# Two places for half of the down weights, a first norm with statistics made ahead, and routing in pieces

### What does this kernel compute?

```python
x = x + attn(layernorm(x), w_aq, w_ak, w_av, w_ao)

def ffn(x):                      # x = layernorm(x)
    sg = einsum('td,sdh->tsh', xf, sw1); su = einsum('td,sdh->tsh', xf, sw3)
    shared_out = einsum('tsh,shd->td', silu(sg) * su, sw2)
    rw, sel = top_k(xf @ router_w.T + experts_bias, 2)
    cw = (one_hot(sel, 8) * softmax(rw)[..., None]).sum(axis=1)
    g = einsum('td,edh->teh', xf, w1); u = einsum('td,edh->teh', xf, w3)
    moe_out = einsum('te,teh,ehd->td', cw, silu(g) * u, w2)
    return moe_out + shared_out
x = x + ffn(layernorm(x))
```

### What was edited?

Three edits stand in one diff. The gathers of the down weights for row groups 8 to 15 (`pool_g2h`) go to one of two places, by whether the sparse block is even or odd; the second place is the attention output's buffer `ot`. They are issued up to a block earlier, ahead of the first half's, and their indices skip where a block has the expert of the block two before. The first norm's statistics are made three tiles ahead of V's copies, in four buffers each instead of two, and of the four conversions issued in that stage one moves to the shared blocks. The routing is cut into pieces placed between the feed-forward's VectorE work (top two in block 8, packing in 9, slots and block tables in 10), the ranking matmuls move up within block 9, and the 32 scatters are issued eight a block from block 10 on, the token gathers one block later. The arithmetic of the routing is the same; below only the heads of the pieces are shown, but for the indices.

```diff
@@ -103,9 +103,9 @@
     bias_rep = sb("bias_rep", 8, F32)
-    stat = sb("stat", 2 * 12, F32)
-    mv = sb("mv", 2 * 2, F32)
-    lnp = sb("lnp", 2 * 3, F32)
+    stat = sb("stat", 4 * 12, F32)
+    mv = sb("mv", 4 * 2, F32)
+    lnp = sb("lnp", 4 * 3, F32)
     mxs = sb("mxs", 8, F32)
@@ -140,6 +140,14 @@
     w2_s = w2v[:, 0:16384]
+    w2_o = ot[:, 0:8192]
+
+    def w2_at(b, hc):
+        return w2_s if b < 0 or hc < 8 or b % 2 else w2_o[:, 0:8192]
+
+    def w2_off(b, hc):
+        return hc * 1024 if b < 0 or hc < 8 or b % 2 else (hc - 8) * 1024
+
 
@@ -203,7 +211,9 @@
     l13 = [sem(f"l13_{i}") for i in range(2)]
-    l2 = [sem(f"l2_{i}") for i in range(8)]
+    l2 = [sem(f"l2_{i}") for i in range(4)]
+    l2e = [sem(f"l2e_{i}") for i in range(4)]
+    l2o = [sem(f"l2o_{i}") for i in range(4)]
     ld_xg = [sem(f"ld_xg{i}") for i in range(2)]
@@ -254,7 +264,8 @@
     RT_SEL = 15
-    RT_IDX = 53
+    RT_SLOT = 36
+    RT_IDX = 58
 
@@ -298,11 +309,11 @@
     def pool_ln(e, g):
-        p = lnp[:, (g % 2) * 3:(g % 2) * 3 + 3]
-        m = mv[:, (g % 2) * 2:(g % 2) * 2 + 2]
+        p = lnp[:, (g % 4) * 3:(g % 4) * 3 + 3]
+        m = mv[:, (g % 4) * 2:(g % 4) * 2 + 2]
         e.wait_ge(ln_ag, g + 1)
-        if g >= 2:
-            e.wait_ge(xn_act, g - 1)
+        if g >= 4:
+            e.wait_ge(xn_act, g - 3)
         e.tensor_scalar_add(p[:, 0:1], m[:, 1:2], EPS).then_inc(ln_pl, 1)
@@ -367,6 +378,16 @@
                              in_offset=bass.IndirectOffsetOnAxis(ap=idx2[:, 8 * b + j:8 * b + j + 1], axis=0),
                              bounds_check=lim, oob_is_err=False).then_inc(l2[j], 16)
 
+    def pool_g2h(e, lim, b, j):
+        if b == 0:
+            e.wait_ge(wo_pe, 32)
+        else:
+            e.wait_ge(w2f_pe, 8 * (NSH + b - 2) + j + 1)
+        o = w2_off(b, 2 * j)
+        e.indirect_dma_start(out=w2_at(b, 2 * j)[:, o:o + 2048], out_offset=None, in_=w2_d[0:NE * 1024, :],
+                             in_offset=bass.IndirectOffsetOnAxis(ap=idx2[:, 8 * b + j:8 * b + j + 1], axis=0),
+                             bounds_check=lim, oob_is_err=False).then_inc((l2e, l2o)[b % 2][j - 4], 16)
+
     def pool_xg(e, lim, b):
         if b >= 2:
             e.wait_ge(xt_pe, b - 1)
@@ -389,7 +410,7 @@
             pool_ln(e, g)
-            if g % 4 == 3:
+            if g in (7, 11, 15):
                 pool_precast(e, npc)
@@ -425,16 +446,16 @@
             if npc < NE * 4:
                 pool_precast(e, npc)
                 npc += 1
-            if n == 11:
+            if n == 10:
                 e.wait_ge(init_d, 48)
-                e.wait_ge(rt, RT_IDX)
-                for tt in range(NTT):
-                    for k in range(2):
-                        e.indirect_dma_start(
-                            out=tb_d, out_offset=bass.IndirectOffsetOnAxis(ap=slot_i[:, 2 * tt + k:2 * tt + k + 1], axis=0),
-                            in_=pk[:, (2 * tt + k) * 2:(2 * tt + k) * 2 + 2], in_offset=None,
-                            bounds_check=lims, oob_is_err=True).then_inc(sc_tb, 16)
-            if n == 13:
+                e.wait_ge(rt, RT_SLOT)
+            if 10 <= n < 14:
+                for i in range(8 * (n - 10), 8 * (n - 9)):
+                    e.indirect_dma_start(
+                        out=tb_d, out_offset=bass.IndirectOffsetOnAxis(ap=slot_i[:, i:i + 1], axis=0),
+                        in_=pk[:, 2 * i:2 * i + 2], in_offset=None,
+                        bounds_check=lims, oob_is_err=True).then_inc(sc_tb, 16)
+            if n == 14:
                 e.wait_ge(ld_tb, 16)
                 e.wait_ge(st_xn[0], 128)
                 e.wait_ge(st_xn[1], 128)
@@ -442,29 +463,30 @@
                 pool_xg(e, limt, 0)
                 pool_xg(e, limt, 1)
             if n == NSH - 1:
+                e.wait_ge(rt, RT_IDX)
                 e.wait_ge(precast, 16 * NE * 4)
                 pool_g13(e, lim13, 0, 0)
+                for j in range(4, 8):
+                    pool_g2h(e, lim2, 0, j)
                 pool_g13(e, lim13, 0, 1)
         for n in range(NSH, NBLK):
             b = n - NSH
             e.wait_ge(a_pe, 4 * n + 1)
-            if b > 0:
-                pool_g2(e, lim2, b - 1, 6)
-                pool_g2(e, lim2, b - 1, 7)
+            if 0 < b < NB:
+                pool_g2h(e, lim2, b, 6)
+                pool_g2h(e, lim2, b, 7)
             if b + 1 < NB:
                 pool_g13(e, lim13, b + 1, 0)
-            for j in range(3):
+            for j in range(4):
                 pool_g2(e, lim2, b, j)
             pool_acc(e, limt, n - 1)
             e.wait_ge(a_pe, 4 * n + 3)
             if b + 2 < NB:
                 pool_xg(e, limt, b + 2)
-            for j in range(3, 6):
-                pool_g2(e, lim2, b, j)
             if b + 1 < NB:
                 pool_g13(e, lim13, b + 1, 1)
-        pool_g2(e, lim2, NB - 1, 6)
-        pool_g2(e, lim2, NB - 1, 7)
+                pool_g2h(e, lim2, b + 1, 4)
+                pool_g2h(e, lim2, b + 1, 5)
         pool_acc(e, limt, NBLK - 1)
 
     def pe_proj(e, r, k0, k1):
@@ -608,11 +630,13 @@
                     e.wait_ge(ls2[hc // 2], 16)
+                elif hc < 8:
+                    e.wait_ge(l2[hc // 2], 16 * (n - NSH + 1))
                 else:
-                    e.wait_ge(l2[hc // 2], 16 * (n - NSH + 1))
+                    e.wait_ge((l2e, l2o)[(n - NSH) % 2][hc // 2 - 4], 16 * ((n - NSH) // 2 + 1))
             for hf in range(2):
-                w = hc * 1024 + hf * 512
-                mm = e.matmul(ps[6 + hf], eoT[n % 2][:, hc * 128:(hc + 1) * 128], w2_s[:, w:w + 512],
+                w = w2_off(n - NSH, hc) + hf * 512
+                mm = e.matmul(ps[6 + hf], eoT[n % 2][:, hc * 128:(hc + 1) * 128], w2_at(n - NSH, hc)[:, w:w + 512],
                               start=hc == 0, stop=hc == 15)
@@ -718,6 +742,8 @@
                 pe_xt(e, n + 1 - NSH)
+            if n == 9:
+                pe_rank(e)
             pe_a(e, n, 2)
@@ -729,23 +755,21 @@
                 pe_lt(e, 2 * n + 2)
-            if n == 9:
-                pe_rank(e)
         pe_t(e, NBLK - 1, 3)
...
     def dve_stats(e, g):
-        st = stat[:, (g % 2) * 12:(g % 2) * 12 + 12]
+        st = stat[:, (g % 4) * 12:(g % 4) * 12 + 12]
         if g < NTT:
...
             e.wait_ge(x2_dve, 2 * (g - NTT) + 2)
-        if g >= 2:
-            e.wait_ge(ln_pl, 3 * (g - 1))
+        if g >= 4:
+            e.wait_ge(ln_pl, 3 * (g - 3))
         e.bn_stats(st[:, 0:6], xs_of(g)[:, 0:512]).then_inc(ln_st, 1)
...
         e.wait_ge(ln_st, 2 * g + 2)
-        e.bn_aggr(mv[:, (g % 2) * 2:(g % 2) * 2 + 2], st).then_inc(ln_ag, 1)
+        e.bn_aggr(mv[:, (g % 4) * 2:(g % 4) * 2 + 2], st).then_inc(ln_ag, 1)
 
@@ -840,80 +864,82 @@
-    def dve_route1(e):
...
-    def dve_route2(e):
...
+    def dve_route_top(e, rnd, k):
...
+    def dve_route_hot(e, rnd, k):
...
+    def dve_route_pack(e):
...
+    def dve_route_cum(e):
...
+    def dve_route_slot(e):
...
+    def dve_route_blk(e):
...
@@ -923,32 +949,41 @@
...
+    def dve_route_idx(e):
+        k = RT_SLOT + 9
         e.wait_ge(rt, k)
         e.memset(sk[:, 0:1], 0.0).then_inc(rt, 1)
         e.tensor_tensor(sk[:, 1:NB], ea[:, 1:NB], ea[:, 0:NB - 1], ALU.is_equal).then_inc(rt, 1)
         k += 2
-        for idx, pc, w in ((idx13, pcol13, 2), (idx2, pcol2, 8)):
+        idx13v = idx13[:, :].rearrange("p (b c) -> p b c", c=2)
+        idx2v = idx2[:, :].rearrange("p (b c) -> p b c", c=8)
+        for part, (dst, pc, w, m) in enumerate(((idx13v, pcol13, 2, 256.0), (idx2v[:, :, 0:4], pcol2[:, 0:4], 4, 1024.0),
+                                                (idx2v[:, :, 4:8], pcol2[:, 4:8], 4, 1024.0))):
+            if part == 2:
+                e.wait_ge(rt, k)
+                e.memset(sk[:, 0:2], 0.0).then_inc(rt, 1)
+                e.tensor_tensor(sk[:, 2:NB], ea[:, 2:NB], ea[:, 0:NB - 2], ALU.is_equal).then_inc(rt, 1)
+                k += 2
             e.wait_ge(rt, k)
-            e.tensor_scalar_mul(eb2, ea, 128.0 * w).then_inc(rt, 1)
+            e.tensor_scalar_mul(eb2, ea, m).then_inc(rt, 1)
             e.wait_ge(rt, k + 1)
             e.scalar_tensor_tensor(eb2, sk, float(SKIP), eb2, ALU.mult, ALU.add).then_inc(rt, 1)
             e.wait_ge(rt, k + 2)
-            e.tensor_tensor(idx[:, :].rearrange("p (b c) -> p b c", c=w),
-                            eb2.rearrange("p (b o) -> p b o", o=1).broadcast_to([128, NB, w]),
+            e.tensor_tensor(dst, eb2.rearrange("p (b o) -> p b o", o=1).broadcast_to([128, NB, w]),
                             pc.rearrange("p (o c) -> p o c", o=1).broadcast_to([128, NB, w]), ALU.add).then_inc(rt, 1)
             k += 3
         assert k == RT_IDX, k
 
     def dve_prog(e):
-        for tt in range(NTT + 1):
-            if tt < NTT:
-                dve_stats(e, tt)
-            if tt > 0:
-                v = tt - 1
-                e.wait_ge(v_pe, 2 * v + 1)
-                e.tensor_copy(va[:, v, 0:4, 0:128],
```

(89 more changed lines are left out.)

### What did one profiled run look like?

How to read it: one execution, slowest core, us unless ns; L and a number is a source line. 1 busy time by engine, 2 the same in 40 slices (tenths; PEclk the granted TensorE clock), 3 DMA queues, 4 the chain that set the end, 5 groups by cost and what they waited for, 6 DMA issues and landing times.

```text
span 2053.2 us, 30250 instructions; the slowest of 8 cores (1982.2 to 2053.2 us)
## 1 busy us (share of the span) xinstructions
PE 1751.0 (85%) x9704; PEld 839.3 (41%) x9704; DVE 496.6 (24%) x1012; ACT 508.7 (25%) x784; POOL 765.8 (37%) x827
## 2 busy tenths in 40 slices
PE   3556888888677999985978989898989889997997
PEld 1222444444333444441434434343444444443443
DVE  1222344443222332320211212121211112121221
ACT  1222566666421222110111111111111111111111
POOL 1114444545100111024024535454544445453553
PEclk9889999999988999997989989999999999998999
DMA  9964999788999999993185484848284857448122
GB/s 204 169 109 57 122 114 113 95 99 103 144 206 161 166 170 173 122 108 40 32 209 91 128 170 125 183 127 183 44 229 80 221 88 230 79 142 166 32 32 31
DMA packets 105954, 261.47 MB, mean 127 GB/s; under 512 B 55904, under 2 KB 56032, under 8 KB 103728
## 3 DMA queue, kind: packets, MB, share of 16 engines
q0 software_dynamic: 90912, 229.10, 66.2%
q1 hardware_dynamic: 14896, 30.45, 5.1%
HBM read 860.68 MB, written 109.39 MB: 472 GB/s over the span
## 4 chain that ended last, share of the span: by engine, by line
PE 68%; DMA 13%; issue 7%; DVE 4%; ACT 3%; POOL 2%; another core or an unknown queue 1%; DVEq 0%; POOLq 0%; ACTq 0%
PE ps L588 17%; PE ps L587 17%; PE ps L615 15%; DMA w2v<-w,wvo 9%; PE ps L483 4%; DMA w13s<-w13b,wvo 3%; PE ps L526 3%; PE ps L657 3%; PE ps L548 3%; PE ps L598 2%; ACT al L1038 2%; PE ps L511 2%; DMA wvo<-wv 1%; DVE al L783 1%
## 5 line engine op out<-in xcount | busy, mean ns | idle before, releaser
L615 PE MATMUL ps<-w2v,al 128*128 128x512 bf16 x1760 | 426.3, 399 | 110.3 <-DMA w2v<-w,wvo 66.1
L587 PE MATMUL ps<-w13s,xr 128*128 128x512 bf16 x1248 | 479.0, 384 | 18.9 <-DMA w13s<-w13b,wvo 18.2
L588 PE MATMUL ps<-w13s,xr 128*128 128x512 bf16 x1248 | 477.6, 383 | 0.0
L366 POOL DMA_INDIRECT w2v<-w,wvo x312 | 311.5, 998 | 161.8 <-PE ps L588 78.4
L810 DVE TENSOR_TENSOR al<-ps,al 128x512 bf16<-128x512 f32 x220 | 152.0, 691 | 706.5 <-ACT al L1046 663.6
L1046 ACT ACTIVATE al<-ps 128x512 bf16<-128x512 f32 x220 | 131.3, 597 | 754.7 <-PE ps L588 675.3
L615 PEld LDWEIGHTS ps<-w2v,al 128*128 128x128 bf16 x1760 | 173.3, 101 | 348.1 <-issue 166.5
L587 PE MATMUL ps<-w13s,al 128*128 128x512 bf16 x512 | 199.8, 390 | 7.7 <-DMA w13s<-w 7.6
L1038 ACT ACTIVATE al<-ps,negm 128x512 bf16<-128x512 f32 (+1 forms) x320 | 188.5, 622 | 71.9 <-PE ps L511 29.8
L588 PE MATMUL ps<-w13s,al 128*128 128x512 bf16 x512 | 199.3, 389 | 0.0
L587 PEld LDWEIGHTS ps<-w13s,xr 128*128 128x128 bf16 x1248 | 123.7, 99 | 152.8 <-issue 26.8
(11 more groups left out here) (122 smaller groups left out, 1496.2 us busy)
## 6 DMA issues: line engine op xcount, KB each, us to landing
w13b<-w POOLq DMA_DIRECT2D x32, 2048.0 KB
ot<-x SPq DMA_DIRECT2D x16, 512.0 KB, 19.4
xr<-x SPq DMA_DIRECT2D x16, 512.0 KB, 13.7
w13s<-w POOLq DMA_DIRECT2D x4, 2048.0 KB, 57.7
out<-xr SPq DMA_DIRECT2D x16, 512.0 KB, 15.0
out<-al POOLq DMA_DIRECT2D x16, 512.0 KB
w2v<-w,wvo POOLq DMA_INDIRECT x312
w2v<-w POOLq DMA_DIRECT2D x8, 512.0 KB, 66.7
```

The lines of the kernel that those rows point to most:

```text
L366: e.indirect_dma_start(out=w2_s[:, j * 2048:(j + 1) * 2048], out_offset=None, in_=w2_d[0:NE * 1024, :], in_offset=bass.IndirectOffsetOnAxi ...
L587: e.matmul(ps[cc % 2], xs[:, kc * 128:(kc + 1) * 128], w13[:, w:w + 512], start=kc == 0, stop=kc == KC - 1)
L588: mm = e.matmul(ps[4 + cc % 2], xs[:, kc * 128:(kc + 1) * 128], w13[:, w + 512:w + 1024], start=kc == 0, stop=kc == KC - 1)
L615: mm = e.matmul(ps[6 + hf], eoT[n % 2][:, hc * 128:(hc + 1) * 128], w2_s[:, w:w + 512], start=hc == 0, stop=hc == 15)
```

### What were the times without the change?

| | |
|---|---|
| measured, median of 3 | 2038.18 us (2034.03 to 2049.48) |
| the profiled execution | 2054.8 us, its span 2053.2 us |
| TensorE busy | 1751.0 us, 85% of the span |
| VectorE / ScalarE / GpSimd busy | 24% / 25% / 37% |
| chain of waits, by engine | TensorE 68%, DMA 13%, issue 7% |
| mean granted TensorE clock, 8 cores | 0.934 to 0.955 |
| moved by DMA | 261.47 MB, GpSimd's queue 229.10 MB of it |

### Faster or slower?

The kernel now needs 3.2% less time.

The changed kernel takes 1975.45 us (median of 4 runs, 1970.75 to 1981.89) against 2038.18 us for the kernel before (median of 3, 2034.03 to 2049.48); the ratio is 0.968, 95% interval 0.962 to 0.975. In some executions, whatever the kernel, the cores of one die show a lower clock and take longer; medians and ratios here leave these out, as the kernel before's fourth run of 2071.69 us. On a second chip the same pair measured 0.966 (0.959 to 0.973). On a third, one execution of the changed kernel took 1992.42 us, and four of the kernel before 2037.62 to 2055.68 us; its profiled one, with core 7 at a mean clock of 0.92, took 2090.3 us.

What follows compares the result with a forecast made beforehand. TensorE was taken as busy 85% of the span, so only stretches where it waits could give time back. Sum: 2038 - 70 (first norm) + 20 (shared weights) - 13 (routing) + 18 (sparse blocks) = 1993 us, range 1958 to 2022.

Steps and rivals of the forecast that it cites:

- First norm: the loop opens and TensorE sets the pace: First norm: statistics three tiles ahead bring a tile from 10.2 to 5.0 to 5.9 us, saving 70 us.
- 20 us given back at the feed-forward's start, by a backlog in the DMA queue: Feed-forward's start: shared weights queue behind conversions and other loads that have 70 us less, costing 20 us.
- Routing: 13 us from spreading: From 880 to 972 us: spreading VectorE's routing and the burst of 32 scatters saves about 13 us.
- Two places: 18 us lost: Sparse blocks: seven changes of expert, with down weights loaded into two places, cost 18 us.
- an early second half does not shorten the queue: Change of expert: 61 us of transfer stays; chunk 3 lands last, five chunks of matmuls follow, some 2.5 us more.
- the second copy lies off the path: Sparse blocks: the second copy of down weights (2 MB, about 15 us) follows in the next block, costing nothing.
- The strongest way to slower: Sparse blocks: seven extra copies, 15 us each, on the path, 105 us, giving 2080 us; slower by over 1%: 0.04.

Runs made afterwards that it cites:

- both pairs: Profiled runs of the kernel before and the changed kernel, unaltered, a first pair and one on a third chip; ratio 0.968 (first chip).
- the first changed run: The changed kernel, unaltered, in the first pair of profiled runs with the kernel before; the changed kernel's median is 1975.45 us, ratio 0.968.

### Why was the prediction right, and which of its steps missed?

The prediction was 1993 us from 2038, a gain of 45 us; the gain was 63 us, and 1975 us lies within its range of 1958 to 2022. The main cause of the measured gain is the first norm: 151.8 us before, 70.6 after, and with this part alone (statistics made three tiles ahead, one conversion moved) the kernel measured 1994.6 us on a chip on which the whole change took 1994.3. Everything else in the diff together is worth nothing that the times show, because the routing's gain and the loss by the two places cancel. That the sum came so near is in part luck: for the two places it was right by two errors that cancelled.

- **First norm: the loop opens and TensorE sets the pace.** Right in kind, wrong in size by 11 us. Predicted 5.0 to 5.9 us a tile and 70 us saved; measured 81 us, with 3.90 us a tile where TensorE sets the pace. The term was worked out with matmuls partly below full clock, as they ran when TensorE idled 3.7 us before each tile. Without the idle time the granted clock rose from 0.84 to 1.00 in the norm, and the 16 matmuls took 3.6 us instead of 5.3. TensorE did not set the pace throughout: in the second half the tiles of x arrived late, up to 5.7 us passed from tile to tile, and the mean was 4.4 us. (15 tiles at 5.0 instead of 10.2 us would have been 78 us by the prediction's own figures, and not 75.)
- **20 us given back at the feed-forward's start, by a backlog in the DMA queue.** Right in kind, large by 7 to 8 us: block 0, where these weights are awaited, grew by 12 us on the first chip and 13 us on the third. With the three conversions left in the norm issued later, the shared weights landed 12.5 us sooner and block 0 took 34.7 us, against 48.4 us with the whole change and 35.1 us in the kernel before on that chip. On the second chip block 0 took 53 to 57 us with the change, so 20 us may have been right there, but the kernel before was not traced on it. The conversions were no free work, though. Moved to blocks 8 to 10 they held up the output stores, blocks 12 to 14 grew by 46 us and block 15 by 15 us, and the kernel measured 2020 us where the whole change measured 1992.
- **Routing: 13 us from spreading.** By the cores' medians blocks 8 to 14 became 21 us shorter, 7 of them in blocks 8 to 11, where VectorE makes the routing. The other 14 go with the scatter burst and come from one die: in the kernel before block 12 lasted 50 to 54 us on cores 5 to 7 and 22 us on cores 0, 1 and 3. Block 15 then took 3 to 7 us longer by the medians, with 10 to 14 us of waiting for the token gathers, issued one block later, on cores 0 and 1. Net 14 to 18 us, close to the term. No run has the routing's change alone; on the second chip the norm's part alone took 1994.6 us, and together with the new routing, with the down weights back in one place, 1971.6 and 1976.3 us, some 20 us less.
- **Two places: 18 us lost.** The sign was right and the sum near, 15 us with both pairs' medians and 26 us by undoing them, but its steps were wrong, and that they cancelled was luck. It was said that an early second half does not shorten the queue and costs 2.5 us at each change of expert (four more groups of four matmuls at 0.22 us would be 3.5). The two places without the second copies took 890.2 us in blocks 17 to 53, against 925.0 us with one place: the early load saved 35 us. It was said that the second copy lies off the path. Leaving it out took these blocks from 939.5 to 890.2 us, 49 us less: 6 us for each of eight copies of 2 MB, where 4 MB of such weights took 30 us in the kernel before. And block 16, where the first expert's second gate/up gather went behind 2 MB of down weights, was not in the sum and cost 11 us.
- **What the new order and the copy get onto the path by.** In these traces GpSimd's DMA queue signals in order. A gather that is skipped and moves nothing is still reported only after the real transfers ahead of it, here a gather issued at 1095.68 and awaited until 1114.89 us, behind 6 MB of the new expert's weights. The same gather of the next block, issued at 1125.86 and awaited until 1141.42 us, stood behind the second copy in that way. With the same bytes, but the gate/up gather and the first half issued ahead of two of the second half's four gathers, TensorE's wait for gate/up weights fell from 85.2 to 23.7 us on one core, and on all eight from 61 to 98 us down to 24 to 43. The Trainium skill, "DMA: Bandwidth & Descriptors", in the section on queues, rings and completion order, says of the hardware-driven queues that each DMA engine consumes descriptors in ring order and that a semaphore's increment lands only after every earlier write from that engine; the trace agrees for GpSimd's queue too, by the 19 us between the issue of that gather without payload and its signal.
- **The strongest way to slower**, all second copies on the path at 15 us each, was the right place to look: copies did reach the path, with 6 us each instead of 15, so 49 us and not 105.

The gain was forecast 18 us too small: 11 us of it is the norm's term and 7 to 8 us the backlog's. The routing (14 to 18 us gained, not 13) and the two places (15 us lost in these pairs, not 18) missed by little; the stages' medians need not add up exactly to the time of the slowest core.

### What carries over to other kernels?

When a stage is a loop over engines with TensorE idle in it, price the opened loop at the matmul time of full clock, not at the one that the idle stage shows, here 3.9 us a tile instead of 5.0 to 5.9, and then ask what sets the pace next, here the arrival of x, with 4.4 us on the mean. Where one queue carries weights, conversions, token gathers and stores, a change is priced by what stands behind each new transfer, skipped gathers included, and not by whether its own data is wanted soon. Before moving such work to a quieter stage, look at what of that stage waits on the same queue.

### What did the runs show of the hardware?

During a burst of 32 scatters of 8 bytes a row, TensorE, VectorE and ScalarE nearly stood still on the cores of one die and not on those of the other. The kernel before on a third chip, core 5, two stretches (length; busy us and count of TensorE, its weight loads, VectorE, ScalarE, GpSimd; clock, DMA share, GB/s) and TensorE's timeline in the second:

```profile
900.00:930.00 30.00, 28.87 (x151) 13.49 (x148) 6.50 (x12) 4.18 (x7) 11.48 (x12) 1.00 1.00 114
930.00:960.00 30.00, 10.68 (x30) 3.25 (x30) 0.42 (x1) 0.00 (x0) 21.58 (x22) 0.64 0.40 41
```

```profile
951.14 0.58 PE L615 MATMUL ps<-w2v,al 128*128 128x512 bf16 x1 [2.33 <-issue]
954.05 0.59 PE L615 MATMUL ps<-w2v,al 128*128 128x512 bf16 x1 [2.33 <-issue]
```

A matmul started every 2.91 us instead of every 0.22, with no data missing that the profile shows, and ScalarE did nothing from 930 to 960 us; the clock fell to 0.64. GpSimd went on issuing a scatter every 1.25 us. On core 0 it issued one every 1.3 us, and there TensorE was busy 29.84 of these 30 us. Spread eight to a block the effect was smaller on most cores, not gone: beyond the 21.6 us of an undisturbed block, blocks 11 to 14 lost 1, 18 and 29 us on cores 6, 7 and 5 of the first changed run, against 28 to 32 before. What stops the engines' issue on the one die was not tried and stays open.
